# Deformable convolution in fp32: the offset side work of TensorE laid out over the 18 steps of a block

### What does this kernel compute?

```python
# x (4, 256, 96, 96) fp32, w (256, 256, 3, 3), w_off (27, 256, 3, 3)
om = _conv3x3(x, w_off) + b_off[None, :, None, None]
off_x, off_y, mask = om[:, 0:9], om[:, 9:18], sigmoid(om[:, 18:27])
sy = off_y + ky[None, :, None, None] + gy[None]
sx = off_x + kx[None, :, None, None] + gx[None]
val = vmap(_bilinear_sample)(x, sy, sx)      # 4 neighbours, zero outside the image
val = val * mask[:, None]                    # (4, 256, 9, 96, 96)
out = einsum('nckhw,ock->nohw', val, w.reshape(COUT, CIN, 9))
inv = gamma * rsqrt(var + EPS)
out = relu(out * inv + (beta - mean * inv))
```

### Which lines change?

TensorE's side work is laid out anew: the rows are turned in steps 0, 2 and 4 into two banks by turns, the convolutions follow in steps 5 to 8 and 9 to 14 in pieces of one or two matmuls, the first in `zo`, the second in `xt`, and both sums are placed in steps 10 and 16. VectorE forms the differences in steps 4, 6, 7 and 8, takes the first offsets in step 13, and takes the second ones in step 1 of the next block, where the mask (step 2) and the coordinates (steps 2 to 5) follow too. The SyncE stream writes the table ahead of the first store. The first pair of blocks and the first two blocks without side work are written out, since they differ in what is left over from the block before. The hunks left out pass the new arguments through the code ahead of the loop, and write VectorE's loops out as the ScalarE hunk does.

```diff
--- before.py
+++ after.py
@@ -29,15 +29,17 @@
 WX1, WY, WX0 = range(FACTORS)
 MATH = 10
 
-CONV_AT = [(0, 1, 2), (6, 7, 8)]
-TURN_AT = (1, 2, 3, 4, 5)
-SHIFT_AT = (3, 9)
-SUM_AT = (4, 10)
-DIFF_AT = (6, 7, 8, 9)
-TAKE_AT = (7, 13)
-CARRY_AT = 11
-MASK_AT = 15
-COORDS_AT = 14
+TURN_AT = (0, 0, 2, 2, 4)
+COPY_AT = (2, 2, 4, 4, 6)
+DIFF_AT = (4, 6, 7, 8)
+CONV_AT = [(5, 5, 6, 7, 8, 8), (9, 10, 11, 12, 13, 14)]
+SHIFT_AT = (10, 16)
+SUM_AT = (10, 16)
+TAKE_AT = 13
+CARRY_AT = 17
+LATE_TAKE_AT = 1
+MASK_AT = 2
+COORDS_AT = 2
 NEXT_AT = 3
 IDX = TILES * TAPS
 WTS = IDX * FACTORS
@@ -122,6 +124,8 @@
 
         zo_early = [zo, acc[0]]
         xt_early = [xt[:, :, :], acc[1][:, :].rearrange("p (r c) -> p r c", r=2)]
+        z_bank = [zo, xt[:, :, :].rearrange("p r c -> p (r c)")]
+        t_bank = [xt[:, :, :], zo[:, :].rearrange("p (r c) -> p r c", r=2)]
 
 
         w_bank = [vt[k // 2][:, k % 2, :] for k in range(4)]
@@ -246,10 +250,10 @@
 
             def pass_block(n, m, i, par, load):
 
+                if n is not None:
+                    write_table(n, i, par)
                 if m is not None:
                     store(m, i, 0)
-                if n is not None:
-                    write_table(n, i, par)
                 if load is not None:
                     x_free(n, i)
                     load()
@@ -340,12 +344,12 @@
 
         @block.scalar
         def _(act):
-            def copy_rows(a, par, v, banks):
+            def copy_rows(a, par, v, banks, first):
 
                 if v == 0:
                     act.wait_ge(rows_free, a + 1)
                 act.wait_ge(xt_ready, a * VISITS + (v + 1))
-                bank = banks[(par * VISITS + v) % len(banks)]
+                bank = banks[(first + v) % len(banks)]
                 rows = min(2, ROWS + 1 - 2 * v)
                 nc.scalar.copy(trow[par][:, 2 * v:2 * v + rows, 0, :], bank[0:W, 0:rows, :]).then_inc(xt_free, 1)
 
@@ -395,7 +399,7 @@
                 nc.scalar.activation(out_sb[h][:, 1, :], acc[1][:, 0:GPIX], ACT.Relu,
                                      bias=bn_bias[:, 1:2], scale=bn_scale[:, 1:2]).then_inc(acc_free, 1)
 
-            def step_b(b, par, s, with_a, last=False, last_a=False):
+            def step_b(b, par, s, with_a, left, last=False, last_a=False):
 
                 if s + 1 < TRIPLES:
                     first_product(b, par, s + 1)
@@ -404,19 +408,20 @@
                 if s == TAPS:
                     finish_group(b, 0)
                 evict(b, s)
-                if with_a and s - 1 in TURN_AT:
-                    copy_rows(b + BPI, par, TURN_AT.index(s - 1), [xt])
+                for v in range(VISITS):
+                    if with_a and s == COPY_AT[v]:
+                        copy_rows(b + BPI, par, v, t_bank, 0)
                 if with_a and s in SHIFT_AT:
-                    shift_partials(b + BPI, SHIFT_AT.index(s), zo)
+                    shift_partials(b + BPI, SHIFT_AT.index(s), z_bank[SHIFT_AT.index(s)])
                 if with_a and s == CARRY_AT and not (last_a and par == 1):
                     carry_rows(b + BPI, par)
-                if with_a and s == MASK_AT:
-                    sigmoid(b + BPI)
-
-            def stage_b(b, par, with_a, last, last_a=False):
+                if left and s == MASK_AT:
+                    sigmoid(b + (BPI - 1))
+
+            def stage_b(b, par, with_a, left, last, last_a=False):
 
                 for s in range(1, TRIPLES):
-                    step_b(b, par, s, with_a, last, last_a)
+                    step_b(b, par, s, with_a, left, last, last_a)
                 if not last:
                     first_product(b + 1, 1 - par, 1)
                     finish_group(b, 1)
...
@@ -456,17 +461,21 @@
                 early(pair)
             act.wait_ge(setup_done, 1)
             first_product(0, 0, 0)
-            step_b(0, 0, 0, False)
-            with act.Fori(0, (BLOCKS - BPI) // 2 - 1) as pair:
+            step_b(0, 0, 0, False, False)
+            stage_b(0, 0, True, False, False)
+            stage_b(1, 1, True, True, False)
+            with act.Fori(1, (BLOCKS - BPI) // 2 - 1) as pair:
                 for par in range(2):
-                    stage_b(pair * 2 + par, par, True, False)
+                    stage_b(pair * 2 + par, par, True, True, False)
             for par in range(2):
-                stage_b(BLOCKS - BPI - 2 + par, par, True, False, last_a=True)
-            with act.Fori((BLOCKS - BPI) // 2, BLOCKS // 2 - 1) as pair:
+                stage_b(BLOCKS - BPI - 2 + par, par, True, True, False, last_a=True)
+            stage_b(BLOCKS - BPI, 0, False, True, False)
+            stage_b(BLOCKS - BPI + 1, 1, False, False, False)
+            with act.Fori((BLOCKS - BPI) // 2 + 1, BLOCKS // 2 - 1) as pair:
                 for par in range(2):
-                    stage_b(pair * 2 + par, par, False, False)
-            stage_b(BLOCKS - 2, 0, False, False)
-            stage_b(BLOCKS - 1, 1, False, True)
+                    stage_b(pair * 2 + par, par, False, False, False)
+            stage_b(BLOCKS - 2, 0, False, False, False)
+            stage_b(BLOCKS - 1, 1, False, False, True)
 
 
         @block.vector
@@ -547,20 +556,22 @@
                     val[s % 2][:, j, :], corners[:, slot, j, 2 * C:3 * C], wts_cur[par][:, col:col + 1],
                     val[s % 2][:, j, :], ALU.mult, ALU.add).then_inc(mixed, 1)
 
-            def stage_b(b, par, with_a, last):
+            def stage_b(b, par, with_a, left, last):
                 for s in range(TRIPLES):
                     for j in range(TRI):
                         if s + 1 < TRIPLES:
                             lerp(b, par, s + 1, j)
                         elif not last:
                             lerp(b + 1, 1 - par, 0, j)
-                        if with_a and s >= COORDS_AT and TRI * (s - COORDS_AT) + j < MATH:
-                            coordinate(b + BPI, TRI * (s - COORDS_AT) + j)
+                        if left and s >= COORDS_AT and TRI * (s - COORDS_AT) + j < MATH:
+                            coordinate(b + (BPI - 1), TRI * (s - COORDS_AT) + j)
                         mix(b, par, s, j)
                     if with_a and s in DIFF_AT:
                         difference(b + BPI, par, DIFF_AT.index(s))
-                    if with_a and s in TAKE_AT:
-                        take_offsets(b + BPI, TAKE_AT.index(s), zo)
+                    if with_a and s == TAKE_AT:
+                        take_offsets(b + BPI, 0, z_bank[0])
+                    if left and s == LATE_TAKE_AT:
+                        take_offsets(b + (BPI - 1), 1, z_bank[1])
                     if s == NEXT_AT and not last:
                         take_block(b + 1, 1 - par)
 
...
@@ -632,26 +647,21 @@
                 pe.wait_ge(x_loaded[par], (a - par) * 16 + 32)
                 pe.wait_ge(carried, a + 1)
 
-            def convolve(a, par, part, banks, third=None):
-
-                if part == 0 and third in (None, 0):
-                    await_rows(a, par)
-                if third in (None, 0):
-                    pe.wait_ge(z_free, a * 2 + (part + 3 - len(banks)))
-                for g in range(HALVES * 3) if third is None else (2 * third, 2 * third + 1):
-                    half, ky = g // 3, g % 3
-                    r = part * GROWS + ky
-                    mm = nc.tensor.matmul(banks[part % len(banks)][0:3 * DXP, 0:GPIX], woff_c[:, g, :],
-                                          xbuf[par][:, half, r * W:(r + GROWS) * W],
-                                          start=(g == 0), stop=(g == HALVES * 3 - 1))
-                if third in (None, 2):
+            def convolve(a, par, part, bank, g):
+
+                half, ky = g // 3, g % 3
+                r = part * GROWS + ky
+                mm = nc.tensor.matmul(bank[0:3 * DXP, 0:GPIX], woff_c[:, g, :],
+                                      xbuf[par][:, half, r * W:(r + GROWS) * W],
+                                      start=(g == 0), stop=(g == HALVES * 3 - 1))
+                if g == HALVES * 3 - 1:
                     mm.then_inc(z_ready, 1)
 
-            def turn_rows(a, par, visits, banks):
+            def turn_rows(a, par, visits, banks, first):
 
                 for v in visits:
-                    bank = banks[(par * VISITS + v) % len(banks)]
-                    pe.wait_ge(xt_free, a * VISITS + (v + 3 - len(banks)))
+                    bank = banks[(first + v) % len(banks)]
+                    pe.wait_ge(xt_free, a * VISITS + (v + 1))
                     for j in range(min(2, ROWS + 1 - 2 * v)):
                         for half in range(HALVES):
                             r = 2 * v + j + 1
@@ -703,13 +713,20 @@
                         transpose_values(b + 1, 0)
                     if not group_end:
                         multiply(b, s)
+                    if with_a and s == TURN_AT[0]:
+                        await_rows(b + BPI, par)
```

(43 more changed lines are left out.)

### Where does the old version spend its time?

One profiled execution on the slowest core, in us unless ns is written; L12 is line 12 of the kernel. 1 busy time (PEld: TensorE's weight loads), 2 busy tenths in 40 slices (PEclk: granted clock), 3 DMA queues, 4 the chain that ended last, 5 costly groups with the idle time before them and its releaser, 6 DMA issues.

```text
span 4284.7 us, 61670 instructions
## 1 busy us (share of the span) xinstructions
PE 3655.1 (85%) x14742; PEld 2245.0 (52%) x14742; DVE 3135.2 (73%) x6059; ACT 2252.8 (53%) x4295; POOL 2903.3 (68%) x2600
## 2 busy tenths in 40 slices
PE   4878889888888888888988888888888888888888
PEld 2545555555555555555555555555555555555555
DVE  1357777777777777777867777777777888888887
ACT  2445555555555555555555555555555555555555
POOL 0046767767676777777777777677667777777775
PEclk7889999999999999999999999999999999999999
DMA  3579999999999999999999999999999999999998
GB/s 106 154 260 381 354 352 366 354 383 369 346 358 368 379 362 343 378 365 363 359 348 381 367 345 370 357 372 359 341 376 359 382 407 394 387 394 406 378 410 346
DMA packets 456950, 1518.75 MB, mean 354 GB/s; under 512 B 49057, under 2 KB 74657, under 8 KB 456361
## 3 DMA queue, kind: packets, MB, share of 16 engines
q0 software_dynamic: 373248, 1359.12, 82.9%
q1 hardware_dynamic: 83396, 156.98, 10.1%
HBM read 1399.51 MB, written 115.62 MB: 354 GB/s over the span
## 4 chain that ended last, share of the span: by engine, by line
issue 27%; DMA 25%; PE 20%; POOL 11%; DVE 10%; ACT 3%; SPq 2%; POOLq 1%; DVEq 0%; ACTq 0%
DMA corners<-corner_table,idx_cur 25%; POOL corners L334 11%; PE acc L688 11%; DVE val L546 5%; PE zo L644 5%; DVE corners L537 4%; PE vt L677 2%; PE xt L658 1%; ACT val L381 1%; PE acc L644 1%; DVE trow L485 1%; SPq L299 1%; POOLq L332 1%; SPq L297 1%; ACT zc L356 0%
## 5 line engine op out<-in xcount | busy, mean ns | idle before, releaser
L334 POOL DMA_INDIRECT corners<-corner_table,idx_cur x2592 | 2901.4, 1119 | 1359.1 <-issue 981.1
L537 DVE SCALAR_TENSOR_TENSOR corners<-corners,wts_cur 128x512 f32<-128x512 f32 x2592 | 1943.0, 750 | 727.1 <-DMA corners<-corner_table,idx_cur 531.2
L688 PE MATMUL acc<-val_c,w_cko 128*128 128x384 f32 x6912 | 2465.2, 503 | 0.0
L381 ACT ACTIVATE val<-corners,wts_cur 128x256 f32<-128x256 f32 x2592 | 1245.1, 506 | 1055.4 <-DVE corners L537 1005.9
L688 PEld LDWEIGHTS acc<-val_c,w_cko 128*128 128x128 f32 x6912 | 1304.2, 198 | 762.5 <-issue 95.3
L546 DVE SCALAR_TENSOR_TENSOR val<-corners,wts_cur,val 128x256 f32<-128x256 f32 x2592 | 1241.6, 479 | 225.3 <-ACT val L381 220.2
L677 PE MATMUL vt<-ident,val 128*128 128x128 f32 x5184 | 893.8, 286 | 543.7 <-DVE val L546 541.6
L677 PEld LDWEIGHTS vt<-ident,val 128*128 128x128 f32 x5184 | 602.0, 143 | 935.7 <-DVE val L546 733.1
L388 ACT COPY val_c<-vt 128x768 f32<-128x768 f32 x864 | 687.3, 795 | 319.9 <-PE vt L677 318.1
L644 PE MATMUL zo<-xbuf,woff_c 128*96 128x384 f32 x1008 | 378.0, 503 | 0.0
L350 ACT COPY trow<-xt 96x512 f32<-96x512 f32 (+1 forms) x210 | 113.4, 540 | 361.1 <-PE xt L658 360.9
(11 more groups left out here) (55 smaller groups left out, 432.1 us busy)
## 6 DMA issues: line engine op xcount, KB each, us to landing
corner_table<-trow SPq DMA_DIRECT2D x48, 1536.0 KB, 17.2
corners<-corner_table,idx_cur POOLq DMA_INDIRECT x2592, 8.2
out<-out_sb SPq DMA_DIRECT2D x96, 384.0 KB, 7.6
xbuf<-in_x SPq DMA_DIRECT2D x80, 384.0 KB, 18.2
xbuf<-in_x SPq DMA_DIRECT2D x4, 864.0 KB, 13.2
xbuf<-in_x SPq DMA_DIRECT2D x4, 672.0 KB, 20.7
corners<-in_L_conv_w SPq DMA_DIRECT2D x2, 1152.0 KB, 8.0
corner_table<-zeros SPq DMA_DIRECT2D x8, 194.0 KB
```

The source lines that it names most:

```text
L334: nc.gpsimd.indirect_dma_start(out=corners[:, slot, j, :], out_offset=None, in_=tables[m], in_offset=bass.IndirectOffsetOnAxis(ap=idx_cur[ ...
L381: nc.scalar.activation(val[s % 2][:, j, :], corners[:, slot, j, 0:C], ACT.Copy, scale=wts_cur[par][:, col:col + 1]).then_inc(product, 1)
L537: nc.vector.scalar_tensor_tensor(rows[:, :, 0, :], rows[:, :, 1, :], wts_cur[par][:, col:col + 1], rows[:, :, 0, :], ALU.mult, ALU.add).th ...
L688: mm = nc.tensor.matmul(acc[oh][:, 0:GPIX], w_cko[:, half * TAPS + tap, oh * P:(oh + 1) * P], val_c[s % 2][:, half, :], start=(tap == 0 an ...
```

### How long did it take before?

| what | value |
|---|---|
| time, median of 3 | 4285.62 us (4284.46 to 4291.15) |
| the profiled execution | 4286.55 us, span 4284.7 us |
| busy: PE / DVE / ACT / POOL | 85% / 73% / 53% / 68% |
| DMA | 1518.75 MB; gathers (software queue) 1359.12 MB, 82.9% of 16 engines' span |
| chain that ended last | issue 27%, DMA 25%, PE 20%, POOL 11%, DVE 10% |
| DVE lerp L537, x2592 | 750 ns each; idle before 727.1 us, mostly for the gather |
| DVE mix L546, x2592 | 479 ns each |
| DVE difference L485, x192 | 680 ns each |
| DVE coordinates, in the chain near 2080 us | 0.21 to 0.27 us each |
| PE convolution L644, x1008 | 503 ns each (records overlap) |

### Faster or slower?

The kernel now needs 3.2% less time.

The kernel after took 4146.03 us (median of 4, 4136.43 to 4150.65), beside 4287.28 us before (median of 4): a ratio of 0.9677, 95% interval 0.9653 to 0.9702, or 141 us less. Its profiled execution took 4136.43 us with a span of 4134.6 us.

What follows compares the result with a forecast made beforehand. Compute, chiefly TensorE's peaks, was taken to hold up gathers in blocks with side work by up to 6.2 us each. Winning 2.6 us over 36 blocks gives 94 us: 4285.6 - 94 = about 4192 us, range 4120 to 4262.

Steps and rivals of the forecast that it cites:

- compute held the DMA up in the blocks with side work: Blocks with side work: gathers wait for compute up to 6.2 us a block, 223 us over 36 blocks.
- TensorE's peaks: Early in a block: one step asks PE for 4.96 us against some 4.1 us of DMA, holding up gathers.
- The size of a piece: Convolution pieces of one or two matmuls at 0.32 us each, so no step asks PE for over 4.2 us.
- the second bank lets a piece go without waiting for the copy before: TensorE's side work: with a second bank, a piece need not wait for the preceding copy; no separate size given.
- VectorE takes over part of the limit: Coordinates move onto DVE's steps 2 to 5: step 4 asks for about 5 us, steps 6 to 8 for 4.4.
- 40% of the gap: Share to be won of the up to 6.2 us by which compute holds gathers up per side-work block.
- The term: Blocks with side work: 2.6 us a block won, 94 us over 36 blocks.
- The rival, VectorE as a wall: DVE's 4.9 us extra work in steps 2 to 8 costs 1 us a block, about 4320 us; slower 0.08.

### Why was the prediction right in its direction and short in size, and named the wrong engine?

The largest cause that the runs single out behind the 141 us (4287.28 to 4146.03 us, ratio 0.9677, interval 0.9653 to 0.9702) is the distance that the change puts between TensorE's side work and ScalarE's reading of it; it carries 63 to 96 us of them. In the kernel before ScalarE came to copy turned rows one step after TensorE had them in its program, stood there for 323.6 us in all between 350 and 3200 us, and its blending products, which stand behind the copy in its stream, came late by as much as 5.1 us; VectorE waited 200.9 us for them. After the change the first wait is gone from the list and the second is 32.5 us. Two runs show that this is cause and not company. The kernel before, given the two steps' distance (and its row turning spread to every second step for it) and nothing else of the change, took 4190.13 us, 96 us of the gain. The kernel after, with ScalarE moved back to one step behind and nothing else, took 4208.84 us, 63 us of the gain lost. The Trainium skill says in "PSUM — Partial Sum Buffer", section "Engine vs sequencer instructions", that the queues of ScalarE, VectorE and GpSimd are strict FIFO; the trace agrees, with the products at 2033.24 us right behind a copy that waited 2.49 us and the three evictions after it.

The rest of the gain is not explained, and neither is the way on which the distance reaches the gathers. GpSimd issues the gathers, and its time in blocks with side work divides into the gather instructions themselves, its wait for a free ring slot, and a rest of 14 to 16 us a block. Per block of 54 gathers, worked out from its busy time and waits between 350 and 3200 us:

| kernel | time, us | block, us | gather instructions, us | wait for a slot, us |
|---|---|---|---|---|
| before | 4287.28 | 86.9 | 62.2 | 9.8 |
| before, with ScalarE's distance | 4190.13 | 84.5 | 62.2 | 7.1 |
| after, ScalarE one step behind | 4208.84 | 84.6 | 61.6 | 7.8 |
| after | 4146.03 | 82.8 | 60.0 | 7.2 |
| before, convolutions three steps later | 4431.22 | 90.3 | 66.8 | 9.3 |

The change shortened both the waits (2.6 us a block) and the gather instructions (2.2 us). Distance added to the kernel before shortened the waits alone; distance taken from the kernel after lengthened mostly the instructions. In the kernel before VectorE was busy for 65% of the time of the gather instructions under 1 us and for 95% of those of 2.5 to 4 us. That VectorE, when it works without a break to catch up, lengthens GpSimd's instructions is a rival to the plain path over full slots; no run tests it.

- **That compute held the DMA up in the blocks with side work was right.** The DMA share there went from 0.96 to 0.99 and the rate from 364 to 381 GB/s; counted by the gathers a block went from 86.9 to 82.8 us, 150 us over 36 blocks, which is the whole difference of the two profiled executions.
- **That TensorE's peaks were what held it up was wrong as the main cause.** The prediction took a step of 4.96 us on TensorE, against 4.1 us of DMA, for what held the gathers up. The sum is real, and PE was busy in those slices, but with the convolutions lumped in thirds again, in steps of 4.5 us, the kernel after took 4160.9 us (ratio 0.9698, interval 0.9664 to 0.9731), not told apart from it, and the kernel before with ScalarE's distance gained 96 us though three steps of a block, not two, came to 4.96 us. It may be that the ring of four gather slots evens out single long steps of TensorE, and not a serial path from TensorE over ScalarE and VectorE back to TensorE; that is a reading, not measured by itself. The prediction does not mention ScalarE's place in the order, so it is in part luck that the time fell into its range.
- **The size of a piece was wrong.** A matmul of the convolution leaves two records and takes 0.65 us, not 0.32: the third of 1.29 us is two matmuls. So steps 5 and 8 of the new order ask TensorE for 3.23 + 1.29 = 4.52 us, above the 4.2 us that "no step" was to pass. In a slice of 5 us with step 5 in it (2030 to 2035 us) it did no harm: the DMA share is 1.02.
- **That the second bank lets a piece go without waiting for the copy before had next to nothing to win.** In the kernel before TensorE's turning waited for the copy 5 times, 13.5 us in the whole run, and 13.4 us after. The 96 us came with one bank each; the second bank is what lets the row pairs be turned by twos and still be copied two steps later.
- **That VectorE takes over part of the limit, and that 40% of the gap would be won, was too low.** The term was 2.6 us a block; 3.8 us came by the two rates (4.2 by the count of gathers), 61% of the 6.2 us gap. Moving only the mask and the coordinates to steps 2 to 5 of the next block, the load that VectorE was to suffer from, left the kernel before at 4282.77 us (ratio 0.9995, interval 0.998 to 1.001). In the kernel after VectorE does fill the slices at 2030 and 2035 us, 5.00 of 5 us, but DMA is at 1.02 and 0.98 there.
- **The rival, VectorE as a wall that makes the kernel slower (4320 us), is refuted** by the 4282.77 us of that run and by the 4146.03 us of the change itself.
- **Open:** 4190 to 4146 us, 44 us between the kernel before with distance and the kernel after. Seen from the other side it is more: with ScalarE one step behind and the convolutions in thirds, the kernel after took 4222.22 us, still 64 us less than before. None of it was taken apart; the candidates are the small pieces (about 15 us, not clear of the noise), the order of rows first and convolutions later, the second bank, the table's write ahead of the store, and the shorter gather instructions that came with them. That the input loads land sooner (18.2 us to 7.8) is not the main cause: in the kernel before with distance alone they still took 16.8 us, and in the kernel before with its convolutions three steps later they took 7.5 us while it was 148 us slower.

### What carries over to other kernels?

Where an engine that carries a link of the main loop also empties another engine's side work, look for that engine's wait on the side work and ask what stands behind it in its stream. Then move the reading one more step away from the writing, which costs a buffer or wider spacing but no work. Do this before cutting the pieces smaller: here distance was worth 63 to 96 us and small pieces about 15, not clear of the noise. An engine that is busy for the whole of a slice is not by that the cause of a short DMA. A wait is a better witness, but its sum is no price: with the coordinates moved, VectorE's wait for products fell from 201 to 157 us and the time stayed. And where an engine issues the transfers, read the length of its instructions beside its waits: GpSimd's gather instructions ran from 0.93 to 8.4 us in the kernel after, and in the run that was 148 us slower the added time stands there.

### What was not expected of the hardware?

In the kernel after, TensorE was granted less clock than before, 0.949 against 0.956 over the span, though the kernel is faster. One of its falls, behind a stretch in which it waits for gathers (slices as above):

```profile
2045.00:2050.00 5.00, 2.64 (x14) 1.56 (x12) 0.00 (x0) 2.33 (x4) 3.78 (x5) 1.00 1.02 367
2050.00:2055.00 5.00, 2.04 (x6) 1.34 (x7) 3.12 (x6) 1.65 (x3) 2.27 (x3) 0.53 1.02 393
2055.00:2060.00 5.00, 5.00 (x17) 2.97 (x17) 3.95 (x8) 3.17 (x8) 3.31 (x4) 0.79 1.03 420
```

TensorE is busy for 2.64 and 2.04 us of two slices, and the clock falls to 0.53, near the lower of its two levels (1.2 of 2.4 GHz). The DMA share stays at 1.02 and 1.03, so here the lower clock held up no gather.

The second surprise is how much the same pieces can cost in other steps: the convolutions three steps later, with the rows left where they were, made 148 us, more than the whole change brought. The time stands in GpSimd's gather instructions, 66.8 us of a block against 62.2, and why they took longer was not tested.
